# Four-layer gated attention kernel, attention stage: the weights buffer in two halves by head, and splits moved in two engines' orders

## The chip, the cores and the metric

One core of one Trainium2 chip. The metric is the device time of one execution in microseconds, the median over runs. The whole kernel, all four layers, runs as one program.

## What is computed

Input x is (8, 128, 512) float32, the context (8, 128, 512). Four gated residual layers follow each other; the third is the one that the change touches.

```python
x = x + tanh(g_xattn[0]) * L0_xattn(ctx, ctx, layernorm(x))     # one head of 128 x 128 per batch item
x = x + tanh(g_ffn[0])   * L0_ffn(layernorm(x), ...)            # gated low-rank experts, top 16 of 64
x = x + tanh(g_xattn[1]) * L1_xattn(layernorm(x), ctx, mask, position_bias, ln_weight, w_q, w_k, w_v, w_out)
x = x + tanh(g_ffn[1])   * L1_ffn(layernorm(x), w1, s1, w2, s2, w3, s3)   # 4-bit weights, silu

# L1_xattn, 32 heads of 128:
x = rmsnorm(hidden) * ln_weight
q, k, v = x @ w_q.T, kv @ w_k.T, kv @ w_v.T                     # each (8, 128, 32 x 128)
score = softmax(where(mask, q k^T + position_bias, -inf)); score = where(mask, score, 0)
out = hidden + (score v) @ w_out.T
```

## The kernel before, in words

**Splits.** Each float32 operand of a product is split into a high part, a copy rounded to fp32r (ScalarE, `copy`, line 633), and a low part, the operand less its high part (GpSimd for weights, `low`, line 534; VectorE for activations, `sub`, line 894). A product is three matmuls, high x high, high x low, low x high (`split_mm`, lines 1338 to 1340).

**Pairs and units.** The heads of the third layer go two at a time: 16 pairs. A pair has four units (`unit(u)`: head u % 2, half u // 2 of the batch items, four items of 128 rows). For each unit TensorE does, in this order (`pair`, line 1529): the q product (`query`, or in pairs 2 on a scheme with seven half-size products per pair, `query_0` to `query_2`, that uses sums of weight blocks and of x blocks), the transposes of the unit before (`transpose_p`, line 1481), the k product (`key`), some "row fills", the scores (`scores`, line 1609), P v of the unit before (`attend`, line 1515), and the rest of the fills. Fills are v products in units 0 and 2 and output products (`output_tile`) in units 1 and 3. The keys of pairs 1 to 5 were made during the first two layers and spilled to DRAM (`k_early`); they come back into `kst`, so these "early" pairs have no `key`. Pairs 0 and 1 are "plain": their q is a plain product of 12 matmuls per unit. Pair 0 is "first": it runs beside the end of the second layer's tail, with the last input tiles (`input_tile`) and early keys in its fills.

**Other engines, each in its own order written out by hand.** ScalarE (`pair`, line 774): the copy of q out of PSUM, the copy of the transposed P (`transposed`), splits of weights, the copy of k (`k_own`), v copies, `attended`, the exponentials of the unit. VectorE (`pair`, line 1176): `maxima` (scores plus mask and bias, row maxima, then their negative `u_nmx`, line 1186), `attended` (low part of P v), adding output tiles into X, and `normed` (scale by the reciprocal sum, line 1196, which releases the transposes). GpSimd (`pair`, line 583): mask plus bias into `bm` (line 588) for each unit, the low parts of weights, and the sums of q weight blocks for the pair to come (`weight_sums`, lines 560 to 566). SP issues the loads of weights of pair n in the order v, q, k, out (`weight_block`, line 414); each waits until the low part of the block before it in that place is made.

**Where weights stand.** Each pair's q, k, v and output blocks are 128 x 1024 float32 in RAW1; their split parts lie in the buffer R. R[8192:12288] holds the experts' first matrix (used by the stage EXPERTS), R[12288:16384] the second (used by MIX, the last products of the second layer). Lines 153 to 156 put the q and v parts in the first of these, the k and output parts in the second.

**The splits that the change moves.**
- For pair 0, ahead of the pairs: ScalarE does `v_high(0)`, `q_main_high(0)`, then the normalisation of half 0 of x and the copies of four transposed input tiles, then `k_high(0, 0)` (lines 748 to 753). GpSimd does `v_lo(0)`, `q_main_lo(0)`, then two powers for each half of x (lines 573 and 575, which wait for VectorE's statistics), then `k_lo(0, 0)` (line 578).
- Within pairs: ScalarE's `q_main_high(i + 1)` stands in unit 3, `v_high(i + 1)` at the end of unit 3 behind the exponentials (line 840). GpSimd does `o_lo(i)`, `q_main_lo(i + 1)`, in some pairs `k_lo(i + 1, 0)`, then `v_lo(i + 1)` at the end of a pair.
- Sums of x: VectorE's `s_step(n)` (line 1163) makes four sums of x blocks in a chain of additions, one each at the end of units (0, 2), (0, 3), (1, 0), (1, 1) (`S_STEPS`), and `s_low(n - 1)` ahead of each chain. ScalarE's `s_high(n)` (line 743), the high part of sum n, waits for chain n and stands behind the exponentials of the same unit (line 836):

```python
                    exped.then_inc(exp_s, 1)
                    if first and u == 1:
                        early_out(EARLY_LAST + 1)
                    if plain and (i, u) in S_STEPS[0:4]:
                        s_high(S_STEPS.index((i, u)))
                    if u == 3 and last:
                        split_2(0, fd0)
                    elif u == 3:
                        v_high(i + 1)
```

Of the kernel before, what the change touches and what calls it, by code (L numbers as in the profile page):

```python
# [29 lines left out]
P = 128  # L30
B = 8
D = 512
# [40 lines left out]
def gated_layers(nc, x, ctx, ctxT, mask, small, norm_w, wq_r, keysT, ab, weights, bias, words, scales, out):  # L73
    with ExitStack() as stack:
# [77 lines left out]
        at_hi, at_lo = cut(R, 4096, 2, T), cut(R, 6144, 2, T)  # L152
        qm_hi, qm_lo = R[:, 8192:9216], R[:, 9216:10240]
        qt_hi, qt_lo = XN_R[:, 2048:2816], XN_R[:, 2816:3584]
        w_hi = {WK: R[:, 12288:13312], WV: R[:, 10240:11264], WO: R[:, 14336:15360]}
        w_lo = {WK: R[:, 13312:14336], WV: R[:, 11264:12288], WO: R[:, 15360:16384]}
        w_sum = RAW2[:, 3328:4096]
# [114 lines left out]
        w_hi_s = [sem(f"w_hi{i}") for i in range(6)]  # L272
        w_ready = [sem(f"w_ready{i}") for i in range(6)]
        w_sum_s = sem("w_sum_s")
        s_in, s_hi_s, s_ready = sem("s_in"), sem("s_hi_s"), sem("s_ready")
# [204 lines left out]
        def _(pool):  # L480
# [64 lines left out]
            def q_main_lo(i):  # L545
                low(Q_MAIN, i + 1, qm_lo, block(WQ), qm_hi)

# [3 lines left out]
            def k_lo(i, h):  # L551
                at = slice(h * D, (h + 1) * D)
                low(K_0 + h, k_pairs(i) + 1, w_lo[WK][:, at], block(WK)[:, at], w_hi[WK][:, at])

# [13 lines left out]
            v_lo(0)  # L568
            q_main_lo(0)
            for h in range(2):  # L570
# [6 lines left out]

            k_lo(0, 0)
            pool.wait_ge(mask_ready, 1)
# [3 lines left out]
            def pair(i, keys, plain=False, then_plain=False, then_keys=False, more=True):  # L583
                pool.wait_ge(ld_bias, i * 16 + 16)
                for u in range(4):
                    h, t = unit(u)
                    pool.wait_ge(bm_free, i * 4 + (u + 1))
                    pool.tensor_tensor(bm[u % 2], madd[:, HB * t:HB * t + HB, :],  # L588
                                       bias_t[:, h:h + 1, :].broadcast_to([P, HB, P]),
                                       ALU.add).then_inc(bm_ready, 1)  # L590
                    if u == 0 and keys:
                        k_lo(i, 1)
                    if u == 0 and not plain:
                        q_sum_lo(i)
# [36 lines left out]
        def _(act):  # L631
# [96 lines left out]
            def q_main_high(i, plain=False):  # L728
                act.wait_ge(ld_w[WQ], i * 16 + 16)
                if not plain:  # L730
                    act.wait_ge(w_sum_s, (i - PLAIN) * 4 + 4)
                copy(qm_hi, block(WQ)).then_inc(w_hi_s[Q_MAIN], 1)

# [4 lines left out]
            def k_high(i, h):  # L738
                at = slice(h * D, (h + 1) * D)
                act.wait_ge(ld_w[WK], k_pairs(i) * 16 + 16)  # L740
                copy(w_hi[WK][:, at], block(WK)[:, at]).then_inc(w_hi_s[K_0 + h], 1)

# [5 lines left out]
            v_high(0)  # L748
            q_main_high(0, plain=True)
            normalise(3, 0)  # L750
            for b in half(0):
                hi_T(grp(LN3_T, b), b, xT_hi)
            k_high(0, 0)

# [19 lines left out]
            def pair(i, first=False, last=False, early=False, plain=False, then_plain=False, then_keys=False):  # L774
# [8 lines left out]
                for u in range(4):  # L783
# [11 lines left out]
                    if u > 0 or not first:  # L795
                        transposed(i, u)
                    if u == 0:
                        if not early:
                            k_high(i, 1)
                        if not plain:  # L800
                            q_sum_high(i)
                    elif u == 2:
                        o_high(i)
                    elif u == 3 and not last:
                        q_main_high(i + 1, then_plain)
# [529 lines left out]
        def _(pe):  # L1335
# [193 lines left out]
            def pair(i, first=False, early=False, plain=False):  # L1529
                def query(u):  # L1530
                    h, half_ = unit(u)
                    t = slice(HALF * half_, HALF * half_ + HALF)
                    if u == 0:
                        pe.wait_ge(w_ready[Q_MAIN], i + 1)
                    for c in range(DC):
                        at = ((0, 1), (3, 2))[h][c // 2] * 256 + c % 2 * P
                        last = split_mm(PS[0], qm_hi[:, at:at + P], qm_lo[:, at:at + P], xT_hi[:, c, t],
                                        xT_lo[:, c, t], c == 0, c == DC - 1)
                    last.then_inc(q_done, 1)

                def term(ps, w, at, xh, xl):
                    for c in range(2):
                        col = slice(at * 256 + c * P, at * 256 + (c + 1) * P)
# [3 lines left out]
                qm, qt = (qm_hi, qm_lo), (qt_hi, qt_lo)  # L1547

                def query_0():
                    pe.wait_ge(w_ready[Q_MAIN], i + 1)  # L1550
                    term(PS[0], qm, 0, xT_hi[:, 0:2, 0:HALF], xT_lo[:, 0:2, 0:HALF])
                    pe.wait_ge(at_lo_s, i * 4 - 1)
                    term(PS[4], qm, 1, xT_hi[:, 2:4, 0:HALF], xT_lo[:, 2:4, 0:HALF])

                def query_1():
                    pe.wait_ge(at_lo_s, i * 4)
                    term(PS[4], qm, 3, s_hi[0], s_lo[0])
                    pe.wait_ge(w_ready[Q_SUM], i - PLAIN + 1)
                    term(PS[0], qt, 1, s_hi[1], s_lo[1])
                    pe.wait_ge(q_s, q_copies(i, 2))  # L1560
                    term(PS[4], qm, 2, s_hi[3], s_lo[3])

                def query_2():
                    pe.wait_ge(q_sum_s, q_sums(i, 2))
                    term(PS[0], qt, 0, s_hi[2], s_lo[2])
                    pe.wait_ge(at_lo_s, i * 4 + 1)
                    term(PS[4], qt, 2, xT_hi[:, 2:4, HALF:T], xT_lo[:, 2:4, HALF:T])

                def key(u):
# [4 lines left out]
                    for c in range(DC):  # L1574
                        at = slice(h * D + c * P, h * D + (c + 1) * P)
                        last = split_mm(PS[1], w_hi[WK][:, at], w_lo[WK][:, at], cT_hi[:, c, t], cT_lo[:, c, t],
                                        c == 0, c == DC - 1)
# [232 lines left out]
```

## Time and profile before

| | us |
|---|---|
| median of 3 runs | 1152.45 |
| lowest, highest | 1151.2, 1154.52 |
| profiled execution, its own time | 1151.8 |
| its span (first to last instruction) | 1150.0 |
| granted clock of TensorE, mean | 0.993 of 2.4 GHz |

A row of the profile gives the start in us from the span's start, the duration in us, the engine, the line of the kernel, the operation, what it writes and reads, and how many instructions are merged into it; in brackets stands how long its engine idled before it and who ended that. PE is TensorE, DVE VectorE, ACT ScalarE, POOL GpSimd. The layers take about 5 to 110 us (first two, up to MIX at 114 to 136), the pairs 138 to 950, the last layer the rest. A TensorE matmul overlaps the next one, so its duration is longer than the distance to the next start.

### The profile page before, as it was taken

To read this page: it belongs to the slowest core of one execution; us is meant where nothing else is said; L and a number is where in the kernel's file an instruction comes from. 1 tells how busy PE (TensorE), PEld (TensorE's weight loads), DVE (VectorE), ACT (ScalarE), POOL (GpSimd) and SP (SyncE) were. 2 spreads that over 40 slices of the span, in tenths; PEclk is the share of its full clock that TensorE was granted. 3 is DMA by queue.
4 is the path that set the end of the run, shared out by engine and by line. 5 is a ranking of instruction groups with operands and counts; after the bars stand their busy time and mean duration, and the time that the engine had idled before them with its cause. 6 is when DMAs were issued, how large, how long until landed. Compare 5 with 4: busy or idle time off the path is not lost.

```text
span 1150.0 us, 18407 instructions
## 1 busy us (share of the span) xinstructions
PE 1117.6 (97%) x6346; PEld 967.5 (84%) x6346; DVE 607.9 (53%) x1602; ACT 445.8 (39%) x1077; POOL 373.6 (32%) x267
## 2 busy tenths in 40 slices
PE   9999989699999999999999999999999998999998
PEld 7788878589889888888888888888888886888886
DVE  5745744465464454343444444344443477777675
ACT  4452244243443453434343443435343345222221
POOL 4250221324434443415152433425151320222121
PEclk9999999899999999999999999999999999999999
DMA  9250101111212211201010101202010011223311
GB/s 346 95 183 19 38 10 51 47 51 56 87 50 64 96 43 45 78 23 55 23 55 23 55 23 55 74 13 68 23 55 23 28 32 74 91 107 110 110 55 73
DMA packets 26574, 74.81 MB, mean 65 GB/s; under 512 B 3872, under 2 KB 5920, under 8 KB 26416
## 3 DMA queue, kind: packets, MB, share of 16 engines
q1 hardware_dynamic: 26336, 74.38, 19.5%
q8 instruction: 17, 0.28, 0.1%
q14 instruction: 13, 0.11, 0.0%
q10 hardware_dynamic: 208, 0.04, 0.0%
HBM read 67.07 MB, written 7.34 MB: 65 GB/s over the span
## 4 chain that ended last, share of the span: by engine, by line
PE 88%; DVE 4%; issue 4%; POOL 2%; ACT 2%; DVEq 0%; POOLq 0%; ACTq 0%
PE psum L1338 24%; PE psum L1340 24%; PE psum L1339 24%; PE psum L1609 5%; PE psum L1515 5%; PE psum L1481 2%; POOL R L534 2%; PE psum L1355 1%; PE psum L1362 1%; ACT R L633 1%; PE psum L1460 1%; DVE XN L1159 0%; ACT RAW L830 0%; DVE stat L905 0%; DVE X L1326 0%
## 5 line engine op out<-in xcount | busy, mean ns | idle before, releaser
L534 POOL TENSOR_TENSOR R<-RAW,R 128x1024 fp32r<-128x1024 f32 (+1 forms) x70 | 143.1, 2051 | 344.8 <-ACT R L633 344.8
L1338 PE MATMUL psum<-R 128*128 128x512 f32 x404 | 163.8, 405 | 1.7 <-DVE R L894 1.4
L1182 DVE CUSTOM_DVE_ANT_0 RAW<-psum,RAW 128x128 f32<-128x128 f32 x256 | 59.2, 287 | 193.9 <-PE psum L1609 193.9
L1338 PE MATMUL psum<-R,cT 128*128 128x256 f32 x512 | 149.2, 291 | 11.1 <-POOL R L534 11.1
L1340 PE MATMUL psum<-R 128*128 128x512 f32 x404 | 158.3, 392 | 0.0
L1339 PE MATMUL psum<-R 128*128 128x512 f32 x404 | 158.0, 391 | 0.0
L1340 PE MATMUL psum<-R,cT 128*128 128x256 f32 x512 | 145.5, 284 | 0.0
L1339 PE MATMUL psum<-R,cT 128*128 128x256 f32 x512 | 145.5, 284 | 0.0
L588 POOL TENSOR_TENSOR RAW<-RAW 128x512 f32<-128x512 f32 x64 | 82.5, 1290 | 170.8 <-DVEq L1187 170.8
L633 ACT ACTIVATE R<-RAW 128x1024 fp32r<-128x1024 f32 (+2 forms) x127 | 99.1, 799 | 98.9 <-DVE RAW L1306 64.6
L1136 DVE SCALAR_TENSOR_TENSOR X<-psum,gate,X 128x512 f32<-128x512 f32 x128 | 92.7, 744 | 82.5 <-PE psum L1340 82.3
L633 ACT ACTIVATE F<-psum 128x512 f32<-128x512 f32 x108 | 64.5, 597 | 185.0 <-PE psum L1340 184.8
L1338 PEld LDWEIGHTS psum<-R,cT 128*128 128x128 f32 x512 | 98.7, 193 | 12.8 <-POOL R L534 8.6
L1338 PE MATMUL psum<-xT_hi,R 128*128 128x512 f32 x264 | 103.0, 390 | 3.7 <-DVE xT_lo L894 3.7
L830 ACT ACTIVATE RAW<-RAW,u_nmx 128x128 f32<-128x128 f32 x256 | 99.4, 394 | 12.1 <-DVE u_nmx L1186 11.9
L633 ACT ACTIVATE kraw<-psum 128x512 f32<-128x512 f32 x72 | 42.4, 597 | 158.3 <-PE psum L1481 151.0
L1340 PE MATMUL psum<-xT_hi,R 128*128 128x512 f32 x264 | 102.8, 389 | 0.0
L1339 PE MATMUL psum<-xT_lo,R 128*128 128x512 f32 x264 | 102.8, 389 | 0.0
L1339 PEld LDWEIGHTS psum<-R,cT 128*128 128x128 f32 x512 | 98.8, 193 | 0.8
L1340 PEld LDWEIGHTS psum<-R,cT 128*128 128x128 f32 x512 | 98.7, 193 | 0.0
L1338 PEld LDWEIGHTS psum<-R 128*128 128x128 f32 x404 | 76.3, 189 | 17.9 <-DVE R L894 1.6
L1340 PEld LDWEIGHTS psum<-R 128*128 128x128 f32 x404 | 76.0, 188 | 16.9
(177 smaller groups left out, 2223.1 us busy)
## 6 DMA issues: line engine op xcount, KB each, us to landing
RAW<-in_weights SPq DMA_DIRECT2D x59, 512.0 KB, 4.2
RAW<-in_words SPq DMA_DIRECT2D x11, 773.0 KB, 4.5
RAW<-in_scales SPq DMA_DIRECT2D x11, 768.0 KB, 5.8
k_early<-kst SPq DMA_DIRECT2D x20, 256.0 KB, 2.1
kst<-k_early SPq DMA_DIRECT2D x20, 256.0 KB, 2.8
kraw<-in_weights SPq DMA_DIRECT2D x10, 256.0 KB, 3.7
RAW<-in_ctxT SPq DMA_DIRECT2D x4, 512.0 KB, 6.6
RAW<-in_ctx SPq DMA_DIRECT2D x1, 2048.0 KB, 13.5
```

Source lines behind the costliest of these rows:

```text
L534: pool.tensor_tensor(lo, raw, hi.bitcast(F32), ALU.subtract).then_inc(w_ready[part], 1)
L588: pool.tensor_tensor(bm[u % 2], madd[:, HB * t:HB * t + HB, :], bias_t[:, h:h + 1, :].broadcast_to([P, HB, P]), ALU.add).then_inc(bm_ready, 1)
L633: return act.activation(o, i, ACT.Copy, **k)
L830: exped = act.activation(E[:, b, :], S2[:, b, :], ACT.Exp, bias=u_nmx[:, b:b + 1], accum_out=u_sum[:, b:b + 1])
L1136: dve.scalar_tensor_tensor(X[:, n, :], PS[fill_bank(i, k, first)], gate[:, 1:2], X[:, n, :], ALU.mult, ALU.add).then_inc(x_added, 1)
L1182: dve.tensor_tensor_reduce(S2[:, b, :], sc[:, b, :], bm[u % 2][:, b, :], 1.0, LOWEST, ALU.add, ALU.max, u_max[:, b:b + 1]).then_inc(max_s, 1)
L1338: pe.matmul(o, wh, mh, start=first, stop=False)
L1339: pe.matmul(o, wh, ml, start=False, stop=False)
L1340: return pe.matmul(o, wl, mh, start=False, stop=last)
L1481: last = pe.transpose(PS[2][:, b * P:(b + 1) * P], E[:, b, :], ident[:])
L1515: last = pe.matmul(av[:, b, :], v[:, HB * t + b, vs], pT[:, b, :], start=True, stop=True)
L1609: last = pe.matmul(sc[:, b, :], queries[:, t], keys[:, b, :], start=True, stop=True)
```

## The change

The buffer R[8192:16384] becomes RW, two halves of 4096 columns. The first half holds the q blocks 0 and 1 (head 0's main blocks), k of head 0 and v; the second half holds q blocks 2 and 3, k of head 1 and the output weights. For pair 0 only the first half of q (new semaphores `q_first_hi`, `q_first`) and `k_high(0, 0)`, `k_lo(0, 0)` are done up front, on both engines ahead of what waits for x; the second half of q is split in unit 0 of pair 0. `q_main_high(i + 1)` stands in unit 2 instead of unit 3 in pairs 2 on, still in unit 3 in pairs 0 and 1. `v_high(i + 1)` stands ahead of `attended` in unit 3. `s_high(n)` stands one unit later, between `attended` and the exponentials. The matmuls are the same in number, shape and order. Cut to its core:

```diff
-        qm_hi, qm_lo = R[:, 8192:9216], R[:, 9216:10240]
+        RW = cut(R, 8192, 2, 4096)
+        qm_hi, qm_lo = RW[:, :, 0:512], RW[:, :, 512:1024]
+        kh_hi, kh_lo = RW[:, :, 1024:1536], RW[:, :, 1536:2048]
+        w_hi = {WV: RW[:, 0, 2048:3072], WO: RW[:, 1, 2048:3072]}
+        w_lo = {WV: RW[:, 0, 3072:4096], WO: RW[:, 1, 3072:4096]}
-        w_hi = {WK: R[:, 12288:13312], WV: R[:, 10240:11264], WO: R[:, 14336:15360]}
-        w_lo = {WK: R[:, 13312:14336], WV: R[:, 11264:12288], WO: R[:, 15360:16384]}
...
             v_lo(0)
-            q_main_lo(0)
+            pool.wait_ge(q_first_hi, 1)
+            pool.tensor_tensor(qm_lo[:, 0], block(WQ)[:, 0:512], qm_hi[:, 0].bitcast(F32), ALU.subtract
+                               ).then_inc(q_first, 1)
+            k_lo(0, 0)
             for h in range(2):
...
                 pool.tensor_tensor(rms[:, o], vareps[:, o], mhalf[:, o], ALU.pow).then_inc(rms_ready, 1)
-            k_lo(0, 0)
...
+                    if u == 0 and then_plain:
+                        low(Q_MAIN, 1, qm_lo[:, 1], block(WQ)[:, 512:1024], qm_hi[:, 1])
                     if u == 0 and keys:
                         k_lo(i, 1)
...
             v_high(0)
-            q_main_high(0, plain=True)
+            act.wait_ge(ld_w[WQ], 16)
+            copy(qm_hi[:, 0], block(WQ)[:, 0:512]).then_inc(q_first_hi, 1)
+            k_high(0, 0)
             normalise(3, 0)
             for b in half(0):
                 hi_T(grp(LN3_T, b), b, xT_hi)
-            k_high(0, 0)
...
                     if u == 0:
+                        if first:
+                            copy(qm_hi[:, 1], block(WQ)[:, 512:1024]).then_inc(w_hi_s[Q_MAIN], 1)
                         if not early:
                             k_high(i, 1)
...
-                    elif u == 3 and not last:
+                    if u == (3 if plain else 2) and not last:
                         q_main_high(i + 1, then_plain)
...
                     if u == 3 and last:
                         split_13(0, fd0)
+                    elif u == 3:
+                        v_high(i + 1)
                     if not first:
                         attended(i, u)
+                    if plain and (i, u) in S_STEPS[1:]:
+                        s_high(S_STEPS.index((i, u)) - 1)
                     act.wait_ge(nmx_s, i * 4 + (u + 1))
...
-                    if plain and (i, u) in S_STEPS[0:4]:
-                        s_high(S_STEPS.index((i, u)))
                     if u == 3 and last:
                         split_2(0, fd0)
-                    elif u == 3:
-                        v_high(i + 1)
...
-                    if u == 0:
+                    if first and u == 0:
+                        pe.wait_ge(q_first, 1)
+                    elif u == (1 if first else 0):
                         pe.wait_ge(w_ready[Q_MAIN], i + 1)
```

The other hunks write the same operands in the new places.

## Rows read from the trace of the kernel before

**Rows 1.** The page, busy time, share of the span and instructions of TensorE.

```profile
PE 1117.6 (97%) x6346; PEld 967.5 (84%) x6346; DVE 607.9 (53%) x1602; ACT 445.8 (39%) x1077; POOL 373.6 (32%) x267
```

**Rows 2.** TensorE's waits: who waited, for whom, us in total, times, longest.

```profile
PE psum L1338 <- POOL R L534: 13.9, 5, 8.4
```

**Rows 3.** TensorE in order of time, pairs 0, 1, 2 and 3.

```profile
146.79 0.67 PE L1338 MATMUL psum<-cT,R 128*128 128x512 f32 x1 [2.87 <-POOL R L534]
...
192.03 1.16 PE L1515 MATMUL psum<-kraw,F 128*128 128x128 f32 x8 [0.94 <-ACT kraw L633]
...
211.13 0.58 PE L1338 MATMUL psum<-R,cT 128*128 128x256 f32 x1 [8.37 <-POOL R L534]
...
227.90 1.20 PE L1609 MATMUL psum<-kst,kraw 128*128 128x128 f32 x8 [1.90 <-ACT kraw L633]
...
237.54 0.60 PE L1481 MATMUL psum<-ident,RAW 128*128 128x128 f32 x4
237.90 0.36 PE L1338 MATMUL psum<-R,cT 128*128 128x256 f32 x1
...
241.11 1.16 PE L1609 MATMUL psum<-kst,kraw 128*128 128x128 f32 x8 [0.82 <-ACT kraw L633]
...
302.32 0.38 PE L1338 MATMUL psum<-R,cT 128*128 128x256 f32 x1 [0.90 <-POOL R L534]
...
334.58 0.60 PE L1481 MATMUL psum<-ident,RAW 128*128 128x128 f32 x4
...
342.99 0.60 PE L1481 MATMUL psum<-ident,RAW 128*128 128x128 f32 x4
344.49 0.38 PE L1338 MATMUL psum<-R,cT 128*128 128x256 f32 x1 [0.90 <-POOL R L534]
```

**Rows 4.** By stretch: length, busy us of each engine, granted clock, DMA.

```profile
146.00:152.00 6.00, 5.21 (x19) 4.27 (x20) 0.00 (x0) 0.56 (x2) 4.43 (x4) 0.72 0.00 0
...
211.10:216.00 4.90, 4.87 (x26) 4.87 (x27) 0.00 (x0) 0.00 (x0) 2.44 (x2) 0.58 0.68 207
...
228.00:232.00 4.00, 4.00 (x20) 3.71 (x21) 1.63 (x10) 1.48 (x5) 1.28 (x1) 0.61 0.23 66
```

**Rows 5.** GpSimd in order of time, pairs 0, 1 and 3.

```profile
144.50 1.01 POOL L575 TENSOR_TENSOR rms<-vareps,mhalf 128x4 f32<-128x4 f32 x1 [0.75 <-DVE vareps L1065]
145.48 1.26 POOL L534 TENSOR_TENSOR R<-RAW,R 128x512 fp32r<-128x512 f32 x1
...
208.73 2.34 POOL L534 TENSOR_TENSOR R<-RAW,R 128x1024 fp32r<-128x1024 f32 x1 [13.34 <-ACT R L633]
...
310.41 1.27 POOL L566 TENSOR_TENSOR RAW<-RAW 128x256 f32<-128x256 f32 x1
...
326.80 2.37 POOL L534 TENSOR_TENSOR R<-RAW,R 128x1024 fp32r<-128x1024 f32 x1 [6.56 <-ACT R L633]
336.83 2.38 POOL L534 TENSOR_TENSOR R<-RAW,R 128x1024 fp32r<-128x1024 f32 x1 [7.66 <-ACT R L633]
341.96 2.38 POOL L534 TENSOR_TENSOR R<-RAW,R 128x1024 fp32r<-128x1024 f32 x1 [2.75 <-ACT R L633]
```

**Rows 6.** ScalarE in order of time, pairs 0 and 3.

```profile
206.66 1.06 ACT L633 ACTIVATE kw<-XN 128x1024 fp32r<-128x1024 f32 x1 [7.45 <-DVEq L1161]
207.62 1.04 ACT L633 ACTIVATE R<-RAW 128x1024 fp32r<-128x1024 f32 x1
...
325.67 1.05 ACT L633 ACTIVATE R<-RAW 128x1024 fp32r<-128x1024 f32 x1
```

**Rows 7.** VectorE in order of time, pairs 0 and 3.

```profile
204.08 2.48 DVE L1159 TENSOR_TENSOR XN<-XN,xT_lo 128x1024 f32<-128x1024 f32 x2
...
329.37 0.17 DVE L1186 TENSOR_SCALAR u_nmx<-u_max 128x4 f32<-128x4 f32 x1
...
332.88 0.69 DVE L1196 TENSOR_TENSOR RAW<-RAW,u_rs 128x512 f32<-128x512 f32 x1
...
337.96 1.29 DVE L1186 TENSOR_SCALAR u_nmx<-u_max 128x4 f32<-128x4 f32 x1
```

More of the change, by code:

```diff
@@ L273, in gated_layers @@
         w_ready = [sem(f"w_ready{i}") for i in range(6)]
+        q_first_hi, q_first = sem("q_first_hi"), sem("q_first")
         w_sum_s = sem("w_sum_s")
@@ L545, in q_main_lo @@
             def q_main_lo(i):
-                low(Q_MAIN, i + 1, qm_lo, block(WQ), qm_hi)
+                low(Q_MAIN, i + 1, qm_lo, block(WQ).rearrange("p (a w) -> p a w", a=2), qm_hi)
             def q_sum_lo(i):
@@ L552, in k_lo @@
                 at = slice(h * D, (h + 1) * D)
-                low(K_0 + h, k_pairs(i) + 1, w_lo[WK][:, at], block(WK)[:, at], w_hi[WK][:, at])
+                low(K_0 + h, k_pairs(i) + 1, kh_lo[:, h], block(WK)[:, at], kh_hi[:, h])
             def weight_sums(i):
@@ L731, in q_main_high @@
                     act.wait_ge(w_sum_s, (i - PLAIN) * 4 + 4)
-                copy(qm_hi, block(WQ)).then_inc(w_hi_s[Q_MAIN], 1)
+                copy(qm_hi, block(WQ).rearrange("p (a w) -> p a w", a=2)).then_inc(w_hi_s[Q_MAIN], 1)
             def q_sum_high(i):
@@ L740, in k_high @@
                 act.wait_ge(ld_w[WK], k_pairs(i) * 16 + 16)
-                copy(w_hi[WK][:, at], block(WK)[:, at]).then_inc(w_hi_s[K_0 + h], 1)
+                copy(kh_hi[:, h], block(WK)[:, at]).then_inc(w_hi_s[K_0 + h], 1)
             def s_high(n):
@@ L1532, in query @@
                     t = slice(HALF * half_, HALF * half_ + HALF)
-                    if u == 0:
+                    if first and u == 0:
+                        pe.wait_ge(q_first, 1)
+                    elif u == (1 if first else 0):
                         pe.wait_ge(w_ready[Q_MAIN], i + 1)
                     for c in range(DC):
-                        at = ((0, 1), (3, 2))[h][c // 2] * 256 + c % 2 * P
-                        last = split_mm(PS[0], qm_hi[:, at:at + P], qm_lo[:, at:at + P], xT_hi[:, c, t],
-                                        xT_lo[:, c, t], c == 0, c == DC - 1)
+                        wh, wl = (w[:, c % 2 * P:(c % 2 + 1) * P] for w in qm(((0, 1), (3, 2))[h][c // 2]))
+                        last = split_mm(PS[0], wh, wl, xT_hi[:, c, t], xT_lo[:, c, t], c == 0, c == DC - 1)
@@ L1539, in query, with qm, qt, term @@
                     last.then_inc(q_done, 1)
-                def term(ps, w, at, xh, xl):
+                def qm(n):
+                    at = slice(n % 2 * 256, n % 2 * 256 + 256)
+                    return qm_hi[:, n // 2, at], qm_lo[:, n // 2, at]
+                def qt(n):
+                    at = slice(n * 256, n * 256 + 256)
+                    return qt_hi[:, at], qt_lo[:, at]
+                def term(ps, w, xh, xl):
                     for c in range(2):
-                        col = slice(at * 256 + c * P, at * 256 + (c + 1) * P)
+                        col = slice(c * P, (c + 1) * P)
@@ L1544, in term @@
                         last = split_mm(ps, w[0][:, col], w[1][:, col], xh[:, c, :], xl[:, c, :], c == 0, c == 1)
                     last.then_inc(q_done, 1)
-                qm, qt = (qm_hi, qm_lo), (qt_hi, qt_lo)
                 def query_0():
                     pe.wait_ge(w_ready[Q_MAIN], i + 1)
-                    term(PS[0], qm, 0, xT_hi[:, 0:2, 0:HALF], xT_lo[:, 0:2, 0:HALF])
+                    term(PS[0], qm(0), xT_hi[:, 0:2, 0:HALF], xT_lo[:, 0:2, 0:HALF])
                     pe.wait_ge(at_lo_s, i * 4 - 1)
-                    term(PS[4], qm, 1, xT_hi[:, 2:4, 0:HALF], xT_lo[:, 2:4, 0:HALF])
+                    term(PS[4], qm(1), xT_hi[:, 2:4, 0:HALF], xT_lo[:, 2:4, 0:HALF])
@@ L1555, in query_1 @@
                 def query_1():
                     pe.wait_ge(at_lo_s, i * 4)
-                    term(PS[4], qm, 3, s_hi[0], s_lo[0])
+                    term(PS[4], qm(3), s_hi[0], s_lo[0])
                     pe.wait_ge(w_ready[Q_SUM], i - PLAIN + 1)
-                    term(PS[0], qt, 1, s_hi[1], s_lo[1])
+                    term(PS[0], qt(1), s_hi[1], s_lo[1])
                     pe.wait_ge(q_s, q_copies(i, 2))
-                    term(PS[4], qm, 2, s_hi[3], s_lo[3])
+                    term(PS[4], qm(2), s_hi[3], s_lo[3])
@@ L1563, in query_2 @@
                 def query_2():
                     pe.wait_ge(q_sum_s, q_sums(i, 2))
-                    term(PS[0], qt, 0, s_hi[2], s_lo[2])
+                    term(PS[0], qt(0), s_hi[2], s_lo[2])
                     pe.wait_ge(at_lo_s, i * 4 + 1)
-                    term(PS[4], qt, 2, xT_hi[:, 2:4, HALF:T], xT_lo[:, 2:4, HALF:T])
+                    term(PS[4], qt(2), xT_hi[:, 2:4, HALF:T], xT_lo[:, 2:4, HALF:T])
                 def key(u):
@@ L1574, in key @@
                     for c in range(DC):
-                        at = slice(h * D + c * P, h * D + (c + 1) * P)
-                        last = split_mm(PS[1], w_hi[WK][:, at], w_lo[WK][:, at], cT_hi[:, c, t], cT_lo[:, c, t],
+                        at = slice(c * P, (c + 1) * P)
+                        last = split_mm(PS[1], kh_hi[:, h, at], kh_lo[:, h, at], cT_hi[:, c, t], cT_lo[:, c, t],
                                         c == 0, c == DC - 1)
```

## The prediction

> **What bounds the kernel now.** I read the busy table of the page first: TensorE is busy 1117.6 us of 1150.0 [rows 1], so only its gaps, and stretches at its lower clock, can be won. The waits of TensorE come next. Five waits for GpSimd's line 534 (the function `low`, which makes the low part of a split) total 13.9 us [rows 2], the largest entry of that view by far. Third, TensorE in order of time shows where they stand [rows 3]. In pair 0, `key(0)` starts after 2.87 us idle at 146.79; `attend` of unit 3 after 0.94 us at 192.03. In pair 1 the first value product starts after 8.37 us at 211.13, and scores after 1.90 us at 227.90 and 0.82 us at 241.11. The first value product of a pair at 344.49 waited 0.90 us; the same gap stands at 302.32 and 386.65, so pairs 3, 4 and 5 have it and the later pairs don't. These eight make 17.6 us; the three not laid to line 534 are laid to ScalarE's copies into kraw. Fourth, the table by stretch [rows 4]: granted clock 0.72 over 146 to 152, 0.58 over 211.1 to 216, and 0.61 over 228 to 232, each right behind one of the long gaps; a share near 0.5 is the 1.2 GHz level, 1.00 the 2.4 GHz one.
>
> Who is late? GpSimd's `k_lo(0, 0)` runs at 145.48, behind two powers that wait for VectorE's statistics, the last one at 144.50 [rows 5]. The v split of pair 1 runs on GpSimd at 208.73 [rows 5] only because ScalarE's high part (start 207.62) stands behind `s_high(1)` at 206.66, for which ScalarE sat 7.45 us idle [rows 6] until VectorE ended the sum chain of `s_step(1)` at 204.08 + 2.48 = 206.56 [rows 7]. The waits of 0.94, 1.90 and 0.82 us follow `s_high(0)`, `(2)` and `(3)` in the same way: the copies of q, of P transposed or of k queue behind them on ScalarE. In pairs 3 to 5 the v split ends at 341.96 + 2.38 = 344.34, just ahead of 344.49 [rows 5, 3].
>
> **The change, part by part.**
>
> 1. First weights (layout, `q_first`, `k_lo(0, 0)` ahead of the powers). The k block of head 0 now lies in the region that EXPERTS has left, so it needn't come behind the MIX products. GpSimd's low part then comes some 20 us before TensorE wants it. Gained: 2.87 us idle, and the low clock behind it, 6.00 x (1 - 0.72) = 1.7 us. Sum 4.5. Can the chain behind it keep up? The key copy, the exponentials and the residual of half 1 all hang on the end of `key(0)`, and the scale of half 1 was ready at 144.50 + 1.01; they move with it. The second half of the q split (512 columns) and its low part now stand in unit 0: GpSimd has one extra instruction of 1.26 us (as the one at 145.48) before the bias add of unit 1, but it lost `k_lo(0, 0)` from the same place, so its queue is as long as before. `query(1)` comes over 2 us behind it. The weight load of q for pair 1 now waits for this low part, some 30 us later than before; SP's next item there is the last spill at about 169 us, and pair 1 splits that block only past 185, so I cost it at nothing.
>
> 2. `s_high(n)` one unit later, between `attended` and the exponentials. By then VectorE has ended that chain, except in unit 0 of pair 1, where the chain of `s_step(1)` (about 5 us) ends near the point at which the scores are ready. Gained: 0.94 + 1.90 + 0.82 = 3.7 us, and the low clock of 228 to 232, 4.00 x 0.39 = 1.6 us. Cost: one copy of 1.06 us ahead of four groups of exponentials. It is hidden while the product of VectorE (`normed`) comes before TensorE's next transposes. In units 1 and 2 over 1 us is left; in unit 0 of pair 1, where the sum chain comes in too, I estimate 0.8 us by adding up these instructions' times along both engines.
>
> 3. `v_high(i+1)` ahead of `attended` and the exponentials of unit 3. In pair 0 the v split runs near 193 instead of 207.62, and its low part ends some 6 us before it is wanted. Gained: 8.37 us idle and 4.90 x (1 - 0.58) = 2.1 us of low clock. In pairs 3 to 5 it takes ScalarE's place of `q_main_high` at about 335.7 and GpSimd's of the q low part, at 336.83 [rows 5]; it ends at 339.21, 5 us sooner. Gained: 3 x 0.90 = 2.7 us.
>
> 4. `q_main_high(i+1)` from unit 3 to unit 2 in pairs 2 to 14. It waits for the weight sums of the next pair. In pair 3 the last of them is at 310.41 + 1.27 = 311.68, and ScalarE gets there behind `o_high`, 325.67 + 1.05 = 326.7 [rows 5, 6]: 15 us to spare. The copy of the key behind it, in pairs 6 on, has over 1 us until the scores. Cost on ScalarE: nothing.
>
> 5. GpSimd's q low part of those pairs moves too, from 336.83 to right behind the o low part, 326.80 + 2.37 = 329.17, until 331.5 [rows 5]. That meets VectorE's `u_nmx` of unit 2 at 329.37, which takes 0.17 us there [rows 7]. At 337.96 the same instruction took 1.29 us, to 339.25, while GpSimd's split of 336.83 ran to 339.21 [rows 7, 5]: VectorE was held until GpSimd let go. So `u_nmx` of unit 2 would end at 331.5 instead of 329.54. ScalarE's exponentials, which now start 1.26 us behind it (at 330.80), start 0.8 us later; VectorE's product at 332.88, 0.69 long, ends at 334.4 instead of 333.57; TensorE's transposes start at 334.58 [rows 7, 3]. Margin 0.2 us: I cost it at 0 in the forecast, between 0 and 4 x (2.13 - 0.15) = 7.9 us at worst (four pairs, 2 to 5). In pairs 6 on, `key(2)` stands ahead of the scores, 12 products or about 2.8 us at full clock, which is more than the 331.5 - 329.37 = 2.1 us of overlap, so `u_nmx` comes behind both splits. The Trainium skill, page "SBUF — State Buffer", section "Who interferes with whom", says that VectorE's `tensor_scalar` in a two-port mode and GpSimd take the shared port pair exclusively, whoever starts first, and the other is blocked for the whole instruction. It speaks against this part; by it VectorE is held for GpSimd's whole 2.4 us, as in the rows, and its other sentence, that a two-input `tensor_tensor` is held too, would add holds for the sum chains of pair 1.
>
> **The sum.** Idle: 2.87 + 0.94 + 8.37 + 1.90 + 0.82 + 2.7 = 17.6. Low clock: 1.7 + 2.1 + 1.6 = 5.4. Restarting the pipeline costs more than the idle figure tells: from the transposes at 237.54 to a value product it is 0.36 us without a wait, at 342.99 it is 1.50 with one [rows 3], so 1.14 for a wait of 0.90; eight waits at 0.1 to 0.24 are 0.8 to 1.9, I take 1.2. Total 24.2. Given back: in pair 1 the weight sums of pair 2 (four GpSimd instructions, since the q load now follows the earlier v split) fall on VectorE's chain `s_step(1)`; at worst each of three VectorE additions waits for one of 0.74 us, and about half of that reaches the transposes. I take 0.9. Net 23.3 against the profiled execution's 1151.8 us (its span 1150.0, with 1.8 around it): 1128.5. The median of the runs is 1152.45, 0.65 above it; the number is kept at 1128.5.
>
> **The rivals.**
>
> - The port gives it back (0.14). The margin of 0.2 us in part 5 fails, and VectorE's chain in unit 2 costs each of four pairs about 1.1 us, 4.4 in all, and the sum chains of pair 1 another 1 to 2: 1134. For it: the 1.29 us row. Against: 1.26 us of slack ahead of the exponentials. The rule on that page is the same mechanism; if it holds for all two-input operations, its time is this one.
> - The early gain is taken up (0.09). In pair 0 the normalisation and the residual of half 1 are late instead, and TensorE waits for `y_ready` in unit 1: the 4.5 us are lost, 1133. Against: they start from `key(0)`'s end, not from a fixed time.
> - Slower (0.03). ScalarE stands in unit 2 of pairs 2 to 14 for the weight sums, with key copy, attended and exponentials queued behind it. It decides from 2.1 us per pair: 13 x 2.1 = 27 eats the gain and 0.3%. At 2.5 us a pair, 23.3 - 32.5 = -9.2: 1161. Against: 15 us to spare in pair 3.
> - It doesn't do what it says (0.02): what ends the waits is a load of the weights and not the split, so they stay, 1151. Against: GpSimd's rows start within 0.1 us of ScalarE's end.
>
> **The numbers.** The forecast holds 0.72, its own range 1126 to 1131.5. The range, 1125.5 to 1136, takes in the restart term at its upper end (0.7 more), the give-back at nothing (0.9), the spread of the runs, and the first two rivals. Faster by over 0.3% (3.5 us, about what a measurement can tell from no change): 0.72 + 0.14 + 0.09 = 0.95; within: 0.02; slower: 0.03.
>
> **What would show it.** TensorE's waits should keep none for line 534, and no idle over 0.5 us between 140 and 260; the granted clock should be 1.00 in every stretch from 135 on. GpSimd's three splits at the end of a pair: o and q back to back in unit 2, v in unit 3. `u_nmx` should show two long ones per pair in pairs 2 to 5. The period of pairs 3 to 5, 42.2 us now (344.49 against 302.32), should be 41.0. It is wrong if the gap at 211 survives in another place, if ScalarE idles before `q_main_high`, or if the transposes of unit 3 wait for VectorE in pairs 2 to 5.

## The result and the profile after

The changed kernel takes 1125.34 us (median of 4 runs, 1125.05 to 1125.81), the kernel before 1152.89 beside it on the same chip: ratio 0.9762, 95% interval 0.9745 to 0.9778. The profiled execution of after took 1125.81, its span 1124.0. The forecast was 1128.5 with a range from 1125.5 to 1136, so the gain is larger than forecast, and the median lies 0.16 us below the range.

The busy line of the page, after (it answers to [rows 1]):

```profile
PE 1108.6 (99%) x6346; PEld 964.0 (86%) x6346; DVE 624.5 (56%) x1602; ACT 446.3 (40%) x1078; POOL 374.3 (33%) x268
```

TensorE issues the same 6346 matmuls. VectorE is busy 16.6 us longer than before although it executes the same 1602 instructions. Of the lines of VectorE, `u_nmx` grew most, from 23.2 to 38.4 us; the rows below show such instructions getting longer beside GpSimd's. The question is whether any of it reached TensorE. The waits of TensorE, after (who waited, for whom, us in total, times, longest):

```profile
PE psum L1348 <- DVE xT_lo L904: 3.7, 2, 2.4
PE psum L1372 <- POOL ident L487: 1.6, 1, 1.6
...
PE psum L1491 <- DVE RAW L1206: 0.3, 1, 0.3
```

The entry of 13.9 us for GpSimd's split [rows 2] is gone, and so are the copies into kraw. What remains was there before, but for 0.3 us for VectorE's `normed` (line 1206) and one wait of 1.5 us in the first layer, at 32 us, which comes and goes between executions of this kernel (0.3 us in e0_after, none in e12_after_again). TensorE in order of time, after, at the places of [rows 3]:

```profile
144.55 0.39 PE L1348 MATMUL psum<-cT,R 128*128 128x512 f32 x1
...
197.20 0.60 PE L1491 MATMUL psum<-ident,RAW 128*128 128x128 f32 x4
197.55 0.36 PE L1348 MATMUL psum<-R,cT 128*128 128x256 f32 x1
...
210.42 1.05 PE L1626 MATMUL psum<-kst,kraw 128*128 128x128 f32 x8
```

`key(0)`, the value products of pair 1 and the scores of its unit 1 start with nothing idle ahead of them. By stretch, after (length, busy us and instructions of each engine, granted clock, DMA); these answer to [rows 4]:

```profile
130.00:152.00 22.00, 21.37 (x130) 18.87 (x129) 12.30 (x33) 10.94 (x20) 8.73 (x8) 1.00 0.08 23
200.00:210.00 10.00, 10.00 (x70) 9.12 (x69) 8.39 (x18) 5.37 (x14) 5.93 (x5) 1.00 0.09 29
943.20:951.20 8.00, 7.93 (x28) 6.40 (x29) 5.55 (x11) 1.97 (x5) 0.00 (x0) 0.79 0.39 137
```

The clock is 1.00 where it had been 0.72, 0.58 and 0.61 (over 200 to 260 as a whole too). It is 0.79 in one new place, behind a 2.4 us gap at the start of the last layer that both kernels have.

**Where the time went.** The waits view cannot say it all, so I compared the start of the first scores matmul of each unit in both profiles. The difference runs:

- At pair 0, unit 0 it is -3.96 us. In this execution the last input tiles came 0.78 us later than in before's profile (the transposes that follow them start at 138.47 against 137.69; in the profiles of the experiments between 137.15 and 138.34). Counted from those transposes, part 1 is worth 4.7 us.
- Up to pair 1, unit 3 it grows to -20.28: steps of -10.42 at pair 1's unit 0 and of -1.24, -2.12 and -2.70 where [rows 3] has the gaps of 0.94, 1.90 and 0.82.
- Pairs 3, 4 and 5 start -1.16, -1.19 and -1.18 each: -23.85.
- Each of pairs 6 to 14 gives -0.29 at the scores of unit 3 and -0.10 at the next pair: nine times 0.39 is 3.5. No part of the forecast has this. (In the profiles of e0_after and e12_after_again these pairs are 0.03 us longer, so the gain there is 0.36 each, 3.2 in all.) At the last scores the difference is -27.35 (914.86 against 942.21).
- The lower clock at 943 takes 1.35 back: -26.0, the difference of the spans. In e0_after and e12_after_again, where the clock stayed at 1.00, the stretch behind the last scores is as long as in before (207.74 and 207.85 us against 207.79).

### The profile page after: what moved, and what is told of

The parts are those of the page before. It is cut to its first block, busy times and chain, and to the rows that moved or that the text cites. A ratio compares the mean times of both kernels' runs of the same rounds, so it can differ in the third digit from the quotient of the medians.

```text
span 1124.0 us, 18409 instructions
## 1 busy us (share of the span) xinstructions
PE 1108.6 (99%) x6346; PEld 964.0 (86%) x6346; DVE 624.5 (56%) x1602; ACT 446.3 (40%) x1078; POOL 374.3 (33%) x268
## 4 chain that ended last, share of the span: by engine, by line
PE 95%; DVE 2%; issue 1%; ACT 1%; DMA 1%; POOL 0%; DVEq 0%; POOLq 0%; ACTq 0%
PE psum L1348 26%; PE psum L1350 26%; PE psum L1349 26%; PE psum L1626 5%; PE psum L1525 5%; PE psum L1491 2%; PE psum L1365 1%; PE psum L1372 1%; PE psum L1470 1%; DMA k_early<-kst 1%; DVE X L1336 0%; DVE xT_lo L904 0%; PE psum L1424 0%; ACT XN L649 0%; PE psum L1425 0%
## 5 line engine op out<-in xcount | busy, mean ns | idle before, releaser
L1350 PEld LDWEIGHTS psum<-R 128*128 128x128 f32 x404 | 75.8, 188 | 16.6
```

The lines of the kernel that those rows point to most:

```text
L1350: return pe.matmul(o, wl, mh, start=False, stop=last)
```

## The experiments

The thirteen runs were made in four sets, each beside the kernel before on the same chip (medians there 1152.21, 1152.51, 1152.53 and 1152.29). Theory K says that the surplus of pairs 6 to 14 is the copy of the key, which in before stands behind `q_main_high`. Theory S says that the 8.37 us hang on `s_high(1)` and not on the place of `v_high`.

| kernel | median us | ratio | 95% interval |
|---|---|---|---|
| e0_after | 1125.54 | 0.9768 | 0.9754 to 0.9781 |
| e12_after_again | 1124.08 | 0.9760 | 0.9746 to 0.9773 |
| e1_q_unit3 | 1132.14 | 0.9826 | 0.9810 to 0.9841 |
| e2_k_first | 1148.84 | 0.9968 | 0.9956 to 0.9981 |
| e10_q_unit2_only | 1145.58 | 0.9939 | 0.9926 to 0.9953 |
| e3_part1_only | 1148.10 | 0.9960 | 0.9946 to 0.9973 |
| e4_s_only | 1137.29 | 0.9871 | 0.9856 to 0.9886 |
| e5_v_only | 1147.99 | 0.9954 | 0.9939 to 0.9969 |
| e9_s_undone | 1136.60 | 0.9870 | 0.9855 to 0.9885 |
| e13_v_undone | 1127.52 | 0.9785 | 0.9771 to 0.9799 |
| e6_q_lo_quarters | 1124.66 | 0.9767 | 0.9750 to 0.9783 |
| e8_warm | 1124.14 | 0.9758 | 0.9745 to 0.9771 |
| e11_both_added | 1124.56 | 0.9757 | 0.9743 to 0.9770 |

### The changed kernel again

> The changed kernel once more, beside the three others of this chip. Both theories: 1125.3 us, ratio to the kernel before 0.976. The stretch behind the transition to the last layer shows again whether the granted clock falls behind the 2.44 us gap there (it did in the first profile of this kernel, 0.81 over 8 us, and not in the one of before).

> The changed kernel, as the yardstick of this chip for the next two: 1125.4 us, ratio 0.9765. Its clock behind the 2.44 us gap may fall (0.8 over 8 us) or not; both were seen.

Neither has an edit. The ten runs lie on two levels: 1123.95 to 1124.32 with a mean clock of 1.000 (six), 1125.54 to 1125.74 with 0.998 (four). The profile of e0_after is of the first kind, its clock 1.00 over the stretch that had 0.79. So the fall of the clock at 943 happens in some executions and not in others, and costs about 1.5 us; for the executions without a profile, that it is this fall is read from the mean clock alone.

### Where the copy of the key stands (part 4)

e1 puts the q split of after back into unit 3:

```diff
-                    if u == (3 if plain else 2) and not last:
+                    if u == 3 and not last:
                         q_main_high(i + 1, then_plain)
```

> The changed kernel with q_main_high back in unit 3, ahead of the copy of k. Theory K (the copy of k stands behind the q split on ScalarE and makes the scores of unit 3 late by 0.29 + 0.10 us in each of pairs 6 to 14): 9 x 0.39 = 3.5 us longer than the changed kernel, 1128.8; the scores of unit 3 show the delay again. Rival (the 0.39 us of a pair come from elsewhere, as the other order of GpSimd's low parts or the new place of the weights): no difference over 0.5 us. In pairs 3 to 5 neither expects a wait, as the v split still starts ahead of the exponentials.

It is 6.6 us slower than after, where theory K gave 3.5. Pairs 6 to 14 lose 0.39 us each, exactly the surplus; but pairs 3 to 5 lose 0.53 each and the step to pair 6 loses 1.76, where the expectation had no wait. That second half is another mechanism: with `v_high` moved up, GpSimd's q, v and k low parts stand in unit 3 back to back, over the products of `normed`. GpSimd, then VectorE, then TensorE of e1 in pair 5, in order of time:

```profile
398.25 6.02 POOL L537 TENSOR_TENSOR R<-RAW,R 128x1024 fp32r<-128x1024 f32 x3 [7.66 <-ACT R L640]
```

```profile
402.40 0.18 DVE L1202 RECIPROCAL u_rs<-u_sum 128x4 f32<-128x4 f32 x1 [0.47 <-ACT RAW L844]
402.62 1.67 DVE L1204 TENSOR_TENSOR u_rs<-u_rs,keep 128x4 f32<-128x4 f32 x1
404.32 1.72 DVE L1206 TENSOR_TENSOR RAW<-RAW,u_rs 128x512 f32<-128x512 f32 x1
```

```profile
406.10 0.66 PE L1491 MATMUL psum<-ident,RAW 128*128 128x128 f32 x4 [1.53 <-DVE RAW L1206]
```

Two products that take 0.16 and 0.69 us elsewhere take 1.67 and 1.72, and TensorE waits 1.53; in pairs 2 to 4 it waits 0.29 to 0.30 at the same place. This is the port rival of the prediction, at the place that the kernel after avoids. The Trainium skill, page "SBUF — State Buffer", section "Who interferes with whom", says that a two-input `tensor_tensor` of VectorE is held by GpSimd as well; the rows agree (0.16 to 1.67).

e2 takes the kernel before and in pairs 6 to 14 only swaps two copies of ScalarE:

```diff
-                    elif u == 3 and not last:
+                    elif u == 3 and not last and (early or plain):
                         q_main_high(i + 1, then_plain)
...
+                    if u == 3 and not last and not (early or plain):
+                        q_main_high(i + 1, then_plain)
```

with the added lines behind the copy of the key.

> The kernel before with one swap: in unit 3 of pairs 6 to 14 ScalarE copies k out of PSUM ahead of q_main_high. Theory K: 9 x 0.39 = 3.5 us shorter than before, ratio 0.997, by itself; all the listed waits of before stay (0.90 in pairs 3 to 5, 8.37, 2.87). Rival (the 0.39 us come from elsewhere): ratio 1.000.

It gained 3.7 us by medians and 3.3 by positions, 0.28 and 0.09 in each of nine pairs, and all waits of TensorE stayed. Theory K is shown; where the smaller part, the 0.09 to 0.10 behind the scores, arises is not. ScalarE of the kernel before in pair 8, unit 3, in order of time; F is the key:

```profile
574.08 0.60 ACT L633 ACTIVATE kraw<-psum 128x512 f32<-128x512 f32 x1 [2.59 <-PE psum L1481]
574.57 1.05 ACT L633 ACTIVATE R<-RAW 128x1024 fp32r<-128x1024 f32 x1
575.52 0.59 ACT L633 ACTIVATE F<-psum 128x512 f32<-128x512 f32 x1
```

and TensorE of before at the same place, followed by its weight loads:

```profile
575.74 0.40 PE L1340 MATMUL psum<-R 128*128 128x512 f32 x1
576.24 0.93 PE L1609 MATMUL psum<-F,XN 128*128 128x128 f32 x6
```

```profile
576.23 0.86 PEld L1609 LDWEIGHTS psum<-F,XN 128*128 128x128 f32 x7 [0.54 <-issue]
```

The same two engines of after:

```profile
549.45 0.60 ACT L640 ACTIVATE kraw<-psum 128x512 f32<-128x512 f32 x1 [2.59 <-PE psum L1491]
549.95 0.59 ACT L640 ACTIVATE F<-psum 128x512 f32<-128x512 f32 x1
```

```profile
551.10 0.39 PE L1350 MATMUL psum<-R 128*128 128x512 f32 x1
551.33 0.94 PE L1626 MATMUL psum<-F,XN 128*128 128x128 f32 x7
```

In before the key is copied at 576.11 and the scores start at 576.24, 0.50 behind the start of the matmul ahead of them. Without the q split between the copies it is 0.23. No row of TensorE shows an idle time there, because the matmul of 575.74 lasts until 576.14 by its record, 0.10 ahead of the scores: starts are pipelined and durations overlap, so a start that is 0.27 late nearly hides in them. Only the distance between starts and the weight load's 0.54 show it.

e10 makes the same move of the q split (all of part 4) alone on the kernel before:

```diff
-                    elif u == 3 and not last:
+                    if u == (3 if plain else 2) and not last:
                         q_main_high(i + 1, then_plain)
```

> The kernel before with q_main_high in unit 2 in pairs 2 on, all else as before. Theory K: 9 x 0.39 = 3.5 us shorter, ratio 0.997, from the scores of unit 3 in pairs 6 to 14 alone; the 0.90 us of pairs 3 to 5 stay, since v_high still ends the wait there. Rival (GpSimd's q low part out of the way also frees something in pairs 3 to 5): over 4.5 us.

The gain is 7.0, twice what theory K gave it, so the rival of over 4.5 holds as well: pairs 6 to 14 give 0.36 each, and pairs 3 to 5 give 1.06 to 1.10 each, with no move of `v_high`. VectorE, ScalarE and GpSimd of e10 in pair 2:

```profile
285.08 2.19 DVE L1186 TENSOR_SCALAR u_nmx<-u_max 128x4 f32<-128x4 f32 x1
...
293.66 0.17 DVE L1186 TENSOR_SCALAR u_nmx<-u_max 128x4 f32<-128x4 f32 x1
```

```profile
295.45 1.04 ACT L633 ACTIVATE R<-RAW 128x1024 fp32r<-128x1024 f32 x1
```

```profile
296.57 2.41 POOL L534 TENSOR_TENSOR R<-RAW,R 128x1024 fp32r<-128x1024 f32 x1 [9.33 <-ACT R L633]
```

GpSimd now has nothing to do when `u_nmx` of unit 3 comes, which therefore takes 0.17 us and not 1.29 [rows 7]. The exponentials, and the v split behind them on ScalarE, come 1.1 us sooner. The hold has moved to `u_nmx` of unit 2 (2.19), where there is slack. So the 0.90 us of pairs 3 to 5 belong to the q split as much as to the place of `v_high`.

### The single parts on the kernel before

e3 is the kernel after with parts 2 to 5 undone: the q split in unit 3 as in e1, `v_high` and `s_high` behind the exponentials. Part 1 alone is left.

```diff
-                    elif u == 3:
-                        v_high(i + 1)
...
-                    if plain and (i, u) in S_STEPS[1:]:
-                        s_high(S_STEPS.index((i, u)) - 1)
...
+                    if plain and (i, u) in S_STEPS[0:4]:
+                        s_high(S_STEPS.index((i, u)))
...
+                    elif u == 3:
+                        v_high(i + 1)
```

> Only the new layout of the weights and the early split of k for pair 0, all else as before. My step 1: 4.5 us shorter than before (2.87 idle, 1.7 low clock), ratio 0.996, the waits at 192 to 241 all stay. Rival (the early gain is taken up by the normalisation of half 1): under 1 us.

4.4 us: step 1 held, and the entry of GpSimd's split keeps 11.1 us of 13.9.

e4 is the kernel before with `s_high` one unit later and nothing else:

```diff
+                    if plain and (i, u) in S_STEPS[1:]:
+                        s_high(S_STEPS.index((i, u)) - 1)
                     act.wait_ge(nmx_s, i * 4 + (u + 1))
...
-                    if plain and (i, u) in S_STEPS[0:4]:
-                        s_high(S_STEPS.index((i, u)))
```

> The kernel before with s_high one unit later, all else as before. As the sum was made (8.4 us of idle laid to v_high): 3.7 + 1.6 = 5.3 us shorter, the 8.4 us wait stays. Theory S (v_high(1) was late because s_high(1) stood ahead of it, so either move frees it): its low part then starts some 6 us sooner, behind the exponentials, and ends about when TensorE wants it: 5.3 + 8.4 + 2.1 = 15 to 16 us shorter, with under 1 us of wait left there. The 0.90 us of pairs 3 to 5 stay in both.

15.2 us. The waits of TensorE in e4, and GpSimd's v low part:

```profile
PE psum L1338 <- POOL R L534: 5.7, 4, 2.9
...
PE psum L1481 <- DVE RAW L1196: 1.3, 1, 1.3
```

```profile
196.87 2.41 POOL L534 TENSOR_TENSOR R<-RAW,R 128x1024 fp32r<-128x1024 f32 x1 [6.59 <-ACT R L633]
```

The wait of 8.4 is gone with `v_high` in its old place: the split ran at 208.73 [rows 5] because `s_high(1)` stood ahead of it, and moving that alone frees it. Theory S is shown. The 5.7 us left are the wait of part 1 and those of pairs 3 to 5. What e4 loses is one wait of 1.3 us for `normed` in pair 1.

e5 is the counterpart, `v_high` alone ahead of `attended`:

```diff
                     if u == 3 and last:
                         split_13(0, fd0)
+                    elif u == 3:
+                        v_high(i + 1)
```

(and its old place emptied).

> The kernel before with v_high(i+1) ahead of attended in unit 3, all else as before. Step 3 of the forecast: 8.4 + 2.1 + 2.7 = 13.2 us shorter plus the restarts, 1139; the waits of 0.94, 1.90 and 0.82 us stay, and in their place a wait of the copy of q behind s_high(1) may show (TensorE's scores of unit 0 of pair 1, up to 3 us), which would leave 10 to 11 us.

4.5 us where I had expected 10 to 13. The waits of TensorE in e5, and ScalarE at the place:

```profile
PE psum L1609 <- ACT kraw L633: 7.5, 3, 4.8
...
PE psum L1338 <- POOL R L534: 2.9, 1, 2.9
PE psum L1481 <- DVE RAW L1196: 2.4, 4, 1.5
```

```profile
208.23 1.06 ACT L633 ACTIVATE kw<-XN 128x1024 fp32r<-128x1024 f32 x1 [8.65 <-DVEq L1161]
209.19 1.07 ACT L633 ACTIVATE kraw<-psum 128x512 f32<-128x512 f32 x2
```

The value products start in time, but ScalarE still sits 8.65 us ahead of `s_high(1)`, and now the copies into kraw stand behind it: the wait has moved to the scores, 4.8 us. Pairs 3 to 5 gain 0.65 each and the step to pair 6 loses 1.74, as in e1.

### The same parts undone on the kernel after

> The changed kernel with s_high back behind the exponentials of its own unit. As my sum had it: 3.7 + 1.6 = 5.3 us longer, 1130.7. Theory S (ScalarE stands in s_high(1) from the end of pair 0 on; with v split early TensorE runs on and waits at the scores of unit 0 of pair 1 for the copy of q behind it, as in the run with v_high alone): 10 to 11 us longer, 1136, a wait of about 4.8 us at those scores and 0.9, 1.5 and 1.3 us at the other three.

```diff
-                    if plain and (i, u) in S_STEPS[1:]:
-                        s_high(S_STEPS.index((i, u)) - 1)
...
+                    if plain and (i, u) in S_STEPS[0:4]:
+                        s_high(S_STEPS.index((i, u)))
```

1136.60, 12.5 above after on the same chip (e12) and 10.7 by the positions in the profiles, where the forecast gives part 2 a value of 5.3; TensorE waits 7.6 us in three for kraw (4.87 of it at the scores of unit 0 of pair 1), as in e5. Theory S holds again.

> The kernel after with v_high(i + 1) back behind the exponentials of unit 3, nothing else undone. Theory M (the moves cover each other): the 8.37 us at 211 hang on s_high(1) alone and the 0.90 us of pairs 3 to 5 on the q split that stood ahead of the v split, so with these two moved the v split is in time from its old place as well; the v low part of pair 0 then runs near 196 to 199 and the value products start without a wait. Median within 1 us of the kernel after on this chip (1124 to 1126.5), no wait for line 537 over 0.3 us. Rival (the forecast's own attribution): v_high's move is what frees the value products; with it undone 8.37 + 2.1 + 2.7 us come back, 1135 to 1138, with a wait of some us for line 537 at the first value product of pair 1. A value between, 1127 to 1130, would mean that the three low parts of pairs 3 to 5 are late again by about an us each.

```diff
-                    elif u == 3:
-                        v_high(i + 1)
                     if not first:
                         attended(i, u)
...
+                    elif u == 3:
+                        v_high(i + 1)
```

1127.52, above the 1126.5 of theory M and far below the rival's 1135. No wait for line 537 (`low` in this kernel) came, so both large attributions of the forecast's step 3 fall. The median lies in the range from 1127 to 1130 that the expectation gave to late low parts in pairs 3 to 5, but not for that reason: those pairs lose 0.1 us each. The place of `v_high` isn't worth nothing: by positions against the profile of after 1.52 us in pair 1 and 0.1 in each of pairs 3 to 5, 1.8 in all (1.3 against those of e0 and e12); the one run of e13 with a mean clock of 1.000 took 1125.86, 1.8 above after's 1124.1 at that clock. VectorE of e13 in pair 1, in order of time:

```profile
196.45 2.15 DVE L1163 TENSOR_TENSOR R<-XN,R 128x1024 fp32r<-128x1024 f32 x1
198.63 2.20 DVE L1166 TENSOR_TENSOR XN<-xT_hi 128x1024 f32<-128x1024 f32 x1
200.87 3.44 DVE L1169 TENSOR_TENSOR XN<-XN,xT_lo 128x1024 f32<-128x1024 f32 x2
```

and of after, where `v_high` stands earlier:

```profile
197.65 1.22 DVE L1163 TENSOR_TENSOR R<-XN,R 128x1024 fp32r<-128x1024 f32 x1
198.90 1.22 DVE L1166 TENSOR_TENSOR XN<-xT_hi 128x1024 f32<-128x1024 f32 x1
200.16 3.31 DVE L1169 TENSOR_TENSOR XN<-XN,xT_lo 128x1024 f32<-128x1024 f32 x2
...
207.07 0.69 DVE L1206 TENSOR_TENSOR RAW<-RAW,u_rs 128x512 f32<-128x512 f32 x1
```

In e13 GpSimd's v low part (195.11 to 197.52) and two bias adds (to 201.97) lie over the sum chain of VectorE, which ends 0.8 us later; `s_high` follows it and the transposes wait 1.29 us. In after they are done at 194.82, ahead of the chain, and `normed` ends at 207.76 just ahead of the transposes at 207.91.

### GpSimd's hold of VectorE (part 5), and the gap at 943

In e6 the q low part of after is four instructions of 256 columns instead of one:

```diff
-                low(Q_MAIN, i + 1, qm_lo, block(WQ).rearrange("p (a w) -> p a w", a=2), qm_hi)
+                raw = block(WQ).rearrange("p (a w) -> p a w", a=2)
+                pool.wait_ge(w_hi_s[Q_MAIN], i + 1)
+                for n in range(4):
+                    a, o = n // 2, slice(n % 2 * 256, n % 2 * 256 + 256)
+                    last = pool.tensor_tensor(qm_lo[:, a, o], raw[:, a, o], qm_hi[:, a, o].bitcast(F32), ALU.subtract)
+                last.then_inc(w_ready[Q_MAIN], 1)
```

> The changed kernel with GpSimd's q low part of pairs 1 to 15 as four instructions of 256 columns, not one of 1024. If a waiting VectorE instruction gets in between two GpSimd instructions, u_nmx of unit 2 in pairs 2 to 5 falls from 2.19 us to 0.8 or less; if GpSimd keeps what both share from one instruction to the next, it stays at 2.2 or grows to 2.8. Time: if the hold of u_nmx costs TensorE nothing, as the forecast has it, the same within 0.5 us; if it costs its 0.7 us of later exponentials four times, 2 to 3 us shorter.

VectorE of after in pair 3, unit 2, then of e6:

```profile
307.87 2.19 DVE L1196 TENSOR_SCALAR u_nmx<-u_max 128x4 f32<-128x4 f32 x1
...
312.19 0.69 DVE L1206 TENSOR_TENSOR RAW<-RAW,u_rs 128x512 f32<-128x512 f32 x1
```

```profile
306.67 0.52 DVE L1201 TENSOR_SCALAR u_nmx<-u_max 128x4 f32<-128x4 f32 x1
```

VectorE gets in between two short GpSimd instructions, and 2.19 becomes 0.52. The starts of the scores stay within 0.04 us a unit and the median within the scatter. So the hold of part 5 exists and costs TensorE nothing: `normed` ends at 312.88, the transposes of after start at 313.08, a margin of 0.2 us.

In e8, 20 small matmuls (`keep_warm(PS[4], 20)`) are issued ahead of the wait that makes the gap at the last layer; e11 has e6's and e8's edits together.

```diff
                 transpose_tile(LN4 + b, b)
+            keep_warm(PS[4], 20)
             pe.wait_ge(drained, LN4 + B)
```

> The changed kernel with 20 extra transposes of the identity into a free PSUM bank in the 2.44 us gap of TensorE between attention and last layer; 8 take 0.89 us, so 20 take 2.2 us, inside the gap. If the fall of the granted clock behind it follows from that gap: clock 1.00 over the 16 us behind it and 1.4 us shorter, 1124. If the fall comes and goes without it: no difference.

> The changed kernel with both additions, the q low part in quarters and the 20 transposes in the gap ahead of the last layer. If the fall of the clock there is what the transposes take away: runs close together, at 1124.0 us, 1.4 below the changed kernel. The quarters give nothing by themselves (TensorE doesn't wait for that hold). If the transposes do nothing, the runs spread as those of the changed kernel, 1124 to 1126.

TensorE of e8 in order of time:

```profile
940.31 2.35 PE L1372 MATMUL psum<-ident 128*128 128x128 f32 x20
942.91 0.47 PE L1348 MATMUL psum<-xT_hi,R 128*128 128x512 f32 x1 [0.25 <-DVE xT_lo L904]
```

In ten runs of e8 and e11 none was at the level with the fall at 943; of the kernel after's 14, eight were, and of its ten on the same two chips four. Their medians, 1124.14 and 1124.56, are near after's undisturbed level, 1124.1. So it seems that the matmuls take away a scatter and no more; so few runs don't prove it, and no version is shown to be faster than after.

## Why the forecast was right or wrong, by its steps

**The bound.** TensorE's idle and low-clock stretches were most of what could be won, as read; the late starts of pairs 6 to 14 stood in neither. The terms for pairs 0 and 1 were 14.9 + 5.4 and five restarts of 0.15, 21.05; measured from the last input tiles it is 20.28 + 0.78 = 21.06. The terms for pairs 3 to 5 were 3.15 and measured 3.53.

**Step 1** was worth 4.5 and gave 4.7 by positions, 4.4 alone (e3).

**Steps 2 and 3** are right as a sum and wrong in their split. The forecast gave `s_high` 5.3 us and `v_high` 8.37 + 2.1 + 2.7. Alone they give 15.2 (e4) and 4.5 (e5); undone they cost 12.5 by medians, 10.7 by positions (e9), and 1.3 to 1.8 by positions (e13). The forecast had itself read that the v split was late only because it stood behind `s_high(1)`, and then booked the 8.37 us on the wrong side. The sum came right because the change holds both parts: had it lacked part 2, the forecast would have been 5 to 7 us out.

**Step 4 is the step that missed**, by its size: "Cost on ScalarE: nothing" for pairs 6 to 14, and no gain. The sentence that the key copy "has over 1 us until the scores" was not worked out from a row; in before it ended 0.13 us ahead of them and made them late. The term is 3.2 to 3.5 us (0.36 to 0.39 in nine pairs; e1, e2, e10). Without it the median would have been about 1128.8, where the forecast has 1128.5. The move of the q split also does the work in pairs 3 to 5 that step 3 was given: alone it gives 1.06 to 1.10 in each (e10), and the move of `v_high` adds 0.1 to it (e13).

**Step 5** held: a hold of 2.19 us against 2.1 forecast, with a margin of 0.2 us that was enough. The Trainium skill, page "SBUF — State Buffer", section "Who interferes with whom", says that the blocked engine waits out the whole instruction. The 2.19 us beside GpSimd's 2.4 agree, while the 1.29 us of [rows 7] are the rest of an instruction that GpSimd had begun 1.13 us earlier. The transposes behind it did not wait. A hold that the forecast does not have, `normed` at 1.70 to 1.72 us instead of 0.69 in unit 0 of pairs 2 to 5 of after, cost nothing either.

**The 0.9 us given back** did not reach TensorE in this execution. The mechanism came: the two additions of 200.16 took 3.31 us against 2.48 [rows 7], and three weight sums 1.57 to 1.60 each against 0.74, but `normed` was still in time, by 0.15 us where step 2 had estimated 0.8. In e0_after and e12_after_again, the same kernel, it was not. TensorE of e12_after_again:

```profile
207.46 0.66 PE L1491 MATMUL psum<-ident,RAW 128*128 128x128 f32 x4 [0.17 <-DVE RAW L1206]
```

There the scores of unit 1 of pair 1 come 0.37 us later, counted from those of unit 0, than in the profile of after. So the give-back was between 0 and 0.4 us, and 0.9 was too much in all three.

**The closing account.** 23.3 forecast, + 0.9 not given back, + 3.5 of step 4, + 0.4 more in pairs 3 to 5, - 0.78 for the late input and - 1.35 for the clock at 943 in this execution: 26.0, the measured difference. The last two are the scatter of executions.

**The signs named.** No wait for the split, the clock at 1.00 (but for 943), o and q low parts back to back, two long `u_nmx` a pair, a period of 41.0 in pairs 3 to 5: all came. None of them looks at pairs 6 to 14, where the unforecast gain was: their period went from 52.32 to 51.93.

## What to carry to other kernels

Read a pipelined engine by the distance between starts and by the period of each loop, beside its idle rows: a late start that is shorter than the overlap of two durations is in no waits view, and here it was 0.27 us at the scores and 0.39 with what followed, in each of nine pairs. Where several late things stand in one in-order queue, ask of each what is left if it alone is moved: the head of the queue (`s_high(1)`) carried the 8.37 us, and the item that TensorE waited for carried almost none. A slow low part on GpSimd is best put where VectorE has slack behind it; the q split's cost nothing in unit 2 and, with `v_high` moved up, a wait of up to 1.5 us in unit 3 (e1).

## What the hardware showed that I had not expected

The granted clock fell behind the 2.4 us gap of the last layer in the profile of after (0.79 over 8 us) and stayed at 1.00 behind the same gap in those of e0_after and e12_after_again; the whole time has two levels, 1124.1 and 1125.6. VectorE's hold by GpSimd ends with each GpSimd instruction and not with the row of them (2.19 us behind one instruction of 2.4, 0.52 with quarters of it). And the hold works both ways: in the 5 us in which VectorE's two-input chain and GpSimd's weight sums met, both were longer (3.31 for 2.48, 1.60 for 0.74).
